# Expert weights split into two float32r parts: where it is done, where the parts are kept, and when a tile is turned back

### What is the reference?

```python
# layer-0 feed-forward: 8 experts of 512, gates of the best two (zero for the others)
h = gelu(einsum('bsd,edh->bseh', x, w1) + b1)
expert_out = einsum('bseh,ehd->bsed', h, w2) + b2
sel = take_along_axis(expert_out, top_i[..., None], axis=2)
return (top_p[..., None] * sel).sum(axis=2)
...
# layer-1 feed-forward: 8 experts of 2 x 256, no biases
h = xf @ W1[e]; gate, up = h[:, :I], h[:, I:]
eo = silu(gate) * up @ W2[e]
out = out + g[:, None] * eo
...
x = x + 0.5 * ffn0(layernorm(x)); x = x + attn0(layernorm(x)); x = x + 0.5 * ffn0(layernorm(x))
x = x + 0.5 * ffn1(layernorm(x)); x = x + attn1(layernorm(x)); x = x + 0.5 * ffn1(layernorm(x))
```

### What does the change do?

The weights of layer 0 are split once, in ffn0a: ScalarE makes the first part of four experts, GpSimd the first part of the other four (once the gates are made) and the second part of all. Each expert's two parts are written to DRAM during ffn0a and read back into `WS` at the end of attention 0. The raw weights of layer 1 are loaded during ffn0a, split by GpSimd during attention 0 by way of `STAGE1` into DRAM, and read back for ffn1a and again during attention 1 for ffn1b. The parts of one expert now lie together. The second bias of layer 0 is added within the gating on VectorE (`gated`) in place of four matmuls with `GT8` per group. `turn_back` and `finish` come one unit later, the statistics too. The first constants are loaded by ScalarE's queue, and the first statistics no longer wait for them; `b1` and `b2` come transposed from the host.

```diff
-        GT8 = at("GT8", 112, [E, T], F32)
+        STAGE1 = at("STAGE1", 88, [P, 2, 2, 2 * I1 + C1 * D], F32R)
...
-        B2 = sb("B2", [E, P])
+        B2 = sb("B2", [P, E])
...
+        parts0_dram = nc.dram_tensor("split_experts0", [P, 2, E, F0 + C0 * D], F32, kind="Internal").ap()
+        parts1_dram = nc.dram_tensor("split_experts1", [P, 2, E, 2 * I1 + C1 * D], F32, kind="Internal").ap()
...
-            n = E * width
-            return (buf[:, 0:n].rearrange("p (e f) -> p e f", e=E),
-                    buf[:, n:n + E * chunks * D].rearrange("p (e c d) -> p e c d", e=E, c=chunks))
+            both = buf[:, 0:E * (width + chunks * D)].rearrange("p (e n) -> p e n", e=E)
+            return both, both[:, :, 0:width], both[:, :, width:].rearrange("p e (c d) -> p e c d", c=chunks)
...
-        WEIGHTS_AT = 12
+        WRITE_AT, READ_AT = 8, 16
+        BY_SCALAR = 4
...
+            def write_parts0(e):
+
+                sp.wait_ge(s["ffn0a"]["ws"], e + 1)
+                sp.dma_start(parts0_dram[:, :, e, :],
+                             WS[:, :, :].rearrange("p i (e n) -> p i e n", e=E)[:, :, e, :].bitcast(F32)).then_inc(s_out0, DMA)
+
+            def read_parts0(e):
+
+                if e % 2 == 0:
+                    sp.wait_ge(s["attn0"]["pv"], len(CAUSAL) * (e // 2 + 1))
+                sp.dma_start(WS[:, :, :].rearrange("p i (e n) -> p i e n", e=E)[:, :, e, :].bitcast(F32),
+                             parts0_dram[:, :, e, :]).then_inc(s_w[e], DMA)
+
+            def unstage(e):
+
+                sp.wait_ge(s_stage, e + 1)
+                sp.dma_start(parts1_dram[:, :, e, :], STAGE1[:, e % 2, :, :].bitcast(F32)).then_inc(s_unstage[e % 2], DMA)
+
+            def read_parts1(e):
+
+                n = E * (2 * I1 + C1 * D)
+                sp.dma_start(WS[:, :, 0:n].rearrange("p i (e n) -> p i e n", e=E)[:, :, e, :].bitcast(F32),
+                             parts1_dram[:, :, e, :]).then_inc(s_w[e], DMA)
...
-                    if u == RING - 1 and FFN[L] == 0:
-                        sp.dma_start(GT8[:, :], gate_dram[n]).then_inc(s_g8, DMA)
 
             gate_rows("ffn0a")
-            spread_gates("ffn0a", 0, NU)
+            for u in range(NU):
+                spread_gates("ffn0a", u, u + 1)
+                if WRITE_AT <= u < WRITE_AT + E:
+                    write_parts0(u - WRITE_AT)
+                if READ_AT <= u < READ_AT + E:
+                    load_expert(1, a["L1_ffn_W1"], a["L1_ffn_W2"], u - READ_AT, s_w1)
             sp.wait_ge(s["attn0"]["xtps"], NQ)
             sp.dma_start(spread, a["headspread"]).then_inc(s_spread, DMA)
+            sp.wait_ge(s_out0, E * DMA)
+            for e in range(E):
+                unstage(e)
+            for e in range(E):
+                read_parts0(e)
             gate_rows("ffn0b")
-            spread_gates("ffn0b", 0, WEIGHTS_AT)
-            sp.wait_ge(s["ffn0b"]["ws"], E)
-            load_experts(1, a["L1_ffn_W1"], a["L1_ffn_W2"], [s_w1])
-            spread_gates("ffn0b", WEIGHTS_AT, NU)
+            spread_gates("ffn0b", 0, NU)
...
+            NEEDS = [(e * 3 + 2) // 8 for e in range(E)]
             for n in range(NT1):
                 max_rows(n)
+                if n >= NQ + 2 and n % NQ == 2:
+                    hg = n // NQ - 1
+                    sp.wait_ge(A["pv"], NB * NQ * (hg + 1))
+                    for e in range(E):
+                        if NEEDS[e] == hg:
+                            read_parts1(e)
...
+                    if L == "ffn0a":
+                        pe.wait_ge(q["ws"], e + 1)
+                    else:
+                        pe.wait_ge(s_w[e], LOADED[L])
...
-                        if layer == 0:
-                            pe.wait_ge(s_g8, DMA * (NF[L] + 1))
...
-                        cols, k = slice(b * P, (b + 1) * P), g * BPT + b
-                        if layer == 0:
-                            pe.matmul(PS[:, 2, cols], GT8[:, k * P:(k + 1) * P], B2[:, :], start=True, stop=False)
-                            ins = pe.matmul(PS[:, 2, cols], ACC[g % 2][:, cols], IDN[:, :], start=False, stop=True)
-                        else:
-                            ins = pe.transpose(PS[:, 2, cols], ACC[g % 2][:, cols], IDN[:, :])
+                        cols = slice(b * P, (b + 1) * P)
+                        ins = pe.transpose(PS[:, 2, cols], ACC[g % 2][:, cols], IDN[:, :])
...
-                    if u > E and u % E == 1:
+                    if u > E and u % E == 2:
...
+            early = [
+                (IDN[:, :], a["ident"]), (RW0[:, :], a["rw0"]), (RB0[:, :], a["rb0"].partition_broadcast(P)),
+                (IO8[:, :], a["order8"].partition_broadcast(P)), (B1[:, :, :], a["b1t"]), (B2[:, :], a["b2t"]),
+                (LATE, a["late"]), (EXF, a["expand"]),
+            ]
+            assert len(early) == NEARLY
+            with nc.allow_non_contiguous_dma(reason="small constants"):
+                for dst, src in early:
+                    act.dma_start(dst, src).then_inc(s_early, DMA)
...
+            def first_weights(e):
+                act.wait_ge(s_w[e], 2 * DMA)
+                nc.scalar.copy(experts(WS[:, 0, :], *SHAPE[0])[0][:, e, :], experts(W, *SHAPE[0])[0][:, e, :]).then_inc(s_whi, 1)
...
+                if L == "ffn0a":
+                    for e in range(BY_SCALAR - 1):
+                        first_weights(e)
                 act.wait_ge(s_var, STAGE[L])
                 nc.scalar.activation(SD[:, :], VE[:, :], ACT.Sqrt).then_inc(s_sd, 1)
+                if L == "ffn0a":
+                    first_weights(BY_SCALAR - 1)
+                if L == "ffn0b":
+                    for slot in s_unstage:
+                        act.wait_ge(slot, E // 2 * DMA)
...
+                def gated(dst, u, e):
+                    y, gates = PS[:, YBANK[e], :], GB[:, u % RING, :]
+                    if layer == 0:
+                        return v.scalar_tensor_tensor(out=dst, in0=y, scalar=B2[:, e:e + 1], in1=gates, op0=ALU.add, op1=ALU.mult)
+                    return v.tensor_tensor(dst, y, gates, ALU.mult)
...
-                        v.tensor_tensor(GY[:, :], PS[:, YBANK[e], :], GB[:, u % RING, :], ALU.mult).then_inc(q["yd"], 1)
+                        gated(GY[:, :], u, e).then_inc(q["yd"], 1)
...
-                    if u % E == 1:
+                    if u % E == 2:
                         finish(u // E - 1)
-                    if u % E == 2 and L != "ffn1b":
+                    if u % E == 3 and L != "ffn1b":
...
-            def split_experts(L):
-
-                q = s[L]
-                raws = experts(W, *SHAPE[FFN[L]])
-                parts = [experts(WS[:, i, :], *SHAPE[FFN[L]]) for i in range(2)]
-                for e in range(E):
-                    if L == "ffn0a" and e % 2 == 0:
-                        pool.wait_ge(s_w0[e // 2], 4 * DMA)
-                    if e == 1 and L in ("ffn0a", "ffn1a"):
-                        pool.wait_ge(q["xn"], NQ)
-                    if e == 2:
-                        pool.wait_ge(q["xs"], NQ)
-                    for w in range(2):
-                        src, hi, lo = raws[w][:, e], parts[0][w][:, e], parts[1][w][:, e]
-                        pool.tensor_copy(hi, src).then_inc(s_wlink, 1)
-                        first_parts[0] += 1
-                        pool.wait_ge(s_wlink, first_parts[0])
-                        ins = pool.tensor_tensor(lo, src, hi.bitcast(F32), ALU.subtract)
-                    ins.then_inc(q["ws"], 1)
-
+            raw0, raw1 = experts(W, *SHAPE[0])[0], experts(W, *SHAPE[1])[0]
+            first, second = (experts(WS[:, i, :], *SHAPE[0])[0] for i in range(2))
+
+            for e in range(BY_SCALAR):
+                pool.wait_ge(s_whi, e + 1)
+                pool.tensor_tensor(second[:, e, :], raw0[:, e, :], first[:, e, :].bitcast(F32), ALU.subtract).then_inc(s["ffn0a"]["ws"], 1)
             pool.wait_ge(s_early, DMA * NEARLY)
             pool.tensor_copy(EX[:, :, :].rearrange("p i n -> p (i n)"), EXF)
             pool.tensor_scalar(MASK[:, 0, :], IDN[:, :], OUT_OF_SIGHT, None, ALU.mult).then_inc(s_mask, 1)
             pool.tensor_copy(MASK[:, 1, :], LATE).then_inc(s_mask, 1)
-            split_experts("ffn0a")
+            pool.wait_ge(s_gate, 1)
+            for e in range(BY_SCALAR, E):
+                pool.wait_ge(s_w[e], 2 * DMA)
+                pool.tensor_copy(first[:, e, :], raw0[:, e, :]).then_inc(s_wlink, 1)
+                pool.wait_ge(s_wlink, e - BY_SCALAR + 1)
+                pool.tensor_tensor(second[:, e, :], raw0[:, e, :], first[:, e, :].bitcast(F32), ALU.subtract).then_inc(s["ffn0a"]["ws"], 1)
             pool.wait_ge(s["ffn0a"]["o"], NU)
             ones_column("attn0")
-            pool.wait_ge(s["attn0"]["pv"], len(CAUSAL) * NHG)
-            split_experts("ffn0b")
-            pool.wait_ge(s["ffn0b"]["o"], NU)
+            pool.wait_ge(s["attn0"]["ye"], len(LATER))
             pool.wait_ge(s_w1, 2 * E * DMA)
-            split_experts("ffn1a")
```

(114 more changed lines are left out.)

### What did one profiled run look like?

How to read it: one execution, slowest core, us unless ns; L and a number is a source line. 1 busy time by engine, 2 the same in 40 slices (tenths; PEclk the granted TensorE clock), 3 DMA queues, 4 the chain that set the end, 5 groups by cost and what they waited for, 6 DMA issues and landing times.

```text
span 1974.0 us, 31351 instructions
## 1 busy us (share of the span) xinstructions
PE 1814.7 (92%) x11940; PEld 1046.2 (53%) x11940; DVE 1348.4 (68%) x2440; ACT 1351.2 (68%) x1802; POOL 117.9 (6%) x137
## 2 busy tenths in 40 slices
PE   5899979999998899987996999999999999997798
PEld 4678733333333677766783544444444444435686
DVE  6766652200002766667997899999999999934788
ACT  4777635888987677754553387887788778785454
POOL 5100000000001500022000000000000000003100
PEclk9999985999998799979997599999999999998999
DMA  5311000000000141102210000000000000000222
GB/s 133 67 43 38 27 11 1 1 1 1 1 1 1 27 121 43 38 11 55 65 54 0 1 2 2 2 2 2 2 2 2 2 3 2 2 2 1 69 62 64
DMA packets 39314, 47.57 MB, mean 24 GB/s; under 512 B 8569, under 2 KB 19969, under 8 KB 39169
## 3 DMA queue, kind: packets, MB, share of 16 engines
q1 hardware_dynamic: 39184, 45.74, 8.4%
HBM read 44.15 MB, written 1.57 MB: 23 GB/s over the span
## 4 chain that ended last, share of the span: by engine, by line
PE 46%; DVE 27%; issue 15%; ACT 9%; DMA 1%; DVEq 1%; SPq 0%; ACTq 0%
DVE PM L1144 15%; PE PS L367 10%; PE PS L380 8%; PE PS L522 7%; PE PS L509 7%; ACT XN L758 3%; DVE HS L949 3%; ACT HS L749 2%; PE PS L607 2%; PE PS L531 2%; PE PS L423 2%; PE PS L513 1%; PE PS L345 1%; DVE OS L972 1%; ACT SCR L820 1%
## 5 line engine op out<-in xcount | busy, mean ns | idle before, releaser
L1144 DVE TENSOR_REDUCE PM<-PS 128x1 f32<-128x512 f32 x1024 | 619.8, 679 | 16.4 <-PE PS L607 11.2
L820 ACT ACTIVATE SCR<-PS 128x1024 f32<-128x1024 f32 x512 | 522.8, 1024 | 140.2 <-PE PS L509 139.8
L509 PE MATMUL PS<-STK,STK 32*128 32x512 f32 (+1 forms) x1664 | 397.2, 490 | 6.7 <-ACT SCR L811 3.8
L367 PE MATMUL PS<-XS,WS 128*128 128x512 f32 x1536 | 386.4, 402 | 8.3 <-DVE XN L945 5.1
L607 PE MATMUL PS<-STK,STK 32*128 32x512 f32 x1024 | 382.9, 515 | 9.2 <-DVE PM L1144 4.0
L367 PEld LDWEIGHTS PS<-XS,WS 128*128 128x128 f32 x1536 | 298.6, 195 | 76.2 <-DVE XN L945 7.6
L531 PE MATMUL PS<-SCR,VA 128*32 128x256 f32 (+1 forms) x4096 | 327.1, 391 | 12.4 <-DVE OS L1096 9.6
L949 DVE TENSOR_TENSOR HS<-XN,HS 128x512 fp32r<-128x512 f32 x384 | 268.2, 716 | 95.7 <-ACT HS L749 90.5
L380 PE MATMUL PS<-HS,WS 128*128 128x512 f32 x1152 | 303.6, 410 | 30.2 <-DVE HS L949 22.5
L509 PEld LDWEIGHTS PS<-STK,STK 32*128 32x128 f32 x1664 | 156.2, 186 | 324.2 <-issue 194.9
L749 ACT CAST HS<-XN 128x512 fp32r<-128x512 f32 x384 | 231.2, 622 | 109.1 <-DVE XN L945 108.8
(11 more groups left out here) (127 smaller groups left out, 1030.1 us busy)
## 6 DMA issues: line engine op xcount, KB each, us to landing
GB<-gate_rows SPq DMA_DIRECT2D x128, 256.0 KB, 3.2
W<-in_L_ffn_w SPq DMA_DIRECT2D x16, 256.0 KB, 5.8
W<-in_L_ffn_W SPq DMA_DIRECT2D x8, 256.0 KB, 4.4
W<-in_L_ffn_W SPq DMA_DIRECT2D x8, 128.0 KB, 4.7
out<-X SPq DMA_DIRECT2D x4, 256.0 KB, 3.7
WA<-in_wa SPq DMA_DIRECT2D x2, 256.0 KB, 4.0
XN<-in_headspread SPq DMA_DIRECT2D x1, 512.0 KB, 3.1
STK<-max_rows SPq DMA_DIRECT2D x32, 8.0 KB
```

Of the source, the lines that this page charges most:

```text
L367: ins = pe.matmul(PS[:, 4 + c, :], wa[x][:, e, c * P:(c + 1) * P], XS[:, y, g * QT:(g + 1) * QT], start=(i == 0), stop=(i == 2))
L509: ins = pe.matmul(PS[:, bank + i, 0:width], STK[1][rows(j), hg, kb * P:(kb + 1) * P], STK[0][rows(j), hg, q0:q0 + width], start=True, stop ...
L820: nc.scalar.activation(prob[:, k % 2, 2 * part:2 * part + 2, :], PS[:, 2 * part:2 * part + 2, :], ACT.Exp, scale=SCALE1).then_inc(q["ex"], 1)
L1144: v.tensor_reduce(PM[:, (k % HG) * BPT + quarter, i:i + 1], PS[:, 5 + turn[1] % 3, :], AX_X, ALU.max).then_inc(q["mused"], 1)
```

### What were the times without the change?

| | before |
|---|---|
| median of 3 runs | 1969.68 us |
| profiled execution, its own time | 1975.86 us |
| its span | 1974.0 us |
| TensorE matmul busy (PE) | 1814.7 us, 92% |
| VectorE busy (DVE) | 1348.4 us, 68% |
| ScalarE busy (ACT) | 1351.2 us, 68% |
| GpSimd busy (POOL) | 117.9 us, 6% |
| bytes moved by the DMA queues | 47.57 MB, mean 24 GB/s |

### What was expected?

TensorE was taken to bound both layer-0 feed-forward stages, with VectorE's routing chain setting when gates are ready. Terms: 39 + 5 + 3 + 27 = 74 us, giving 1896 us, range 1870 to 1926.

### Did it help?

New time over old: 0.9619, so faster.

The changed kernel takes 1896.06 us (median of four runs, 1895.22 to 1896.32) against 1971.52 us (1967.65 to 1973.40): ratio 0.9619, 95% interval 0.9602 to 0.9636. The forecast was 1896 us.

The account below looks back on a forecast made before the run.

Parts of the forecast that it names:

- Layer-0 boundaries: At the six layer-0 group boundaries, the later turn-back and dropped bias matmuls gain 6.5 us each, 39 us, if the clock stays up.
- The reason given for the clock: At layer-0 boundaries the granted clock falls after the 1.4 us wait; a block of 12 takes 4.05 instead of 2.72 us.
- Layer-1 boundaries: At the six layer-1 group boundaries only 0.85 us of waiting each can be gained; six make 5 us.
- Final turn-backs: The two final turn-backs give 3 us.
- Splitting: In all four feed-forward stages, VectorE's routing chain without GpSimd's load, plus earlier statistics, gains 27 us.
- The 15 us forecast for the three later feed-forward stages: Without GpSimd's splitting load on VectorE's routing chain, each of the three later feed-forward stages gains 5 us.
- The 12 us forecast for the first: In the first feed-forward stage, 9 us without the splitting load and 3 us for an earlier start of the statistics.
- The way to the other side: Gate rows queue behind 8 MB written, 6 MB read (35, 27 us); clock drops; near 1985 us; slower by over 0.3%: 0.03.
- The gated product: On VectorE, the gated product with a bias should cost what the plain one costs.

### Why was the prediction right, and which of its steps were not?

The main cause of the 75.5 us is the group boundaries, where TensorE turns the sum of eight experts back to tokens on the partitions. With the turn-back a unit later and the second bias added by VectorE within the gating, and the weights still split as before, the kernel took 1919.17 us against 1971.26: 52 us of the gain. The rest, 23 us between the medians and 21.6 us between the profiled executions, is GpSimd's splitting taken away from beside VectorE in the three later feed-forward stages: with that work put back, its results used by nobody, the changed kernel took 1917.93 us instead of 1896.06. The stage figures below are differences of single profiled executions; for the boundaries they add up to 58 us where the medians have 52, so each carries an uncertainty of some us.

- **Layer-0 boundaries, 39 us forecast.** Measured 41.1 us (20.3 in the first stage, 20.8 in ffn0b), 6.8 to 6.9 us a boundary: the group read in the traces went from 51.5 us to 44.0, its boundary from 8 us to 0.5. The size was right, though the forecast's own parts (1.4 of waiting, 5.1 for eight small matmuls less 0.6 to 0.9 for four transposes, 1.3 for the slowed block) make 6.9 to 7.2 us and it counted 6.5. The reason given for the clock was wrong. The forecast said that the granted clock falls after the 1.4 us of waiting for the group's last add. With the later turn-back alone that wait was gone, and the clock still fell (0.84 from 102 to 108 us, the block of 12 behind it 4.58 us instead of 3.01) at four of six boundaries. With the bias matmuls alone taken out the wait stayed at 1.41 us, and the clock stayed up at all six. What the clock falls behind is the row of eight small float32 matmuls, 3.3 us long at the full clock; four transposes, 0.6 us, don't do it, with the wait or without it. The wait is not shown to be harmless ahead of the eight: with both, in the kernel before, the clock fell at all six. Which property of the row counts, its length, its 8-row matmuls or its kind, stays open. The Trainium skill, "TensorE: Matmul & The Clock Gate", Part 1, says that the gate goes by how busy the array has been of late; here matmuls without a gap between them were not enough to keep the clock up.
- **The parts don't add.** In the two layer-0 stages the later turn-back alone brings 17.5 us and the bias within the gating alone 29.3; together 41.1, not 46.8. The clock's share can be won only once.
- **Layer-1 boundaries, 5 us forecast.** Measured 10.0 us. The term was mis-sized: it counted only the wait of 0.85 us, while a boundary had cost TensorE 1.5 us (units of 4.08 us, one of 5.6) and costs 0.5 now. From one turn-back to the next it was 34.16 us and is 33.12, which makes 6.2 us for six. And the wait was 0.85 us at four of the six only; at the first boundary of each stage it was 1.95 us, another 2.2 us in all. TensorE's timeline of the kernel before has it so:

```profile
942.39 0.63 PE L404 MATMUL PS<-IDN,OS 128*128 128x128 f32 x4 [1.95 <-DVE OS L972]
```

  From the last 16 logit matmuls of a layer-1 stage to its last turn-back the two boundary edits gain 3.8 us in ffn1a and 4.6 in ffn1b, which is those 8.4 us; the remaining 1.6 us lies between the two stages, and its cause is open.
- **Final turn-backs, 3 us forecast.** Measured about 7 us (3.2 in the stretch of attention 0, which holds the first of them, and 3.8 at ffn0b's end). Nothing overlaps the last turn-back of a stage: eight matmuls took 4.0 us at the end of ffn0a and 4.5 at that of ffn0b, since the clock fell in the midst of them (a pair of rows went from 0.49 us to 0.80), and four transposes take 0.6.
- **Splitting, 27 us forecast.** Measured 21.6 us, by another distribution. The mechanism was right: GpSimd slows VectorE's routing chain. The 15 us forecast for the three later feed-forward stages were 21. The 12 us forecast for the first (9 for the routing chain, 3 for earlier statistics) were 0.5, and this is the step that failed. The gates are ready 7.6 us earlier (49.1 against 56.7 us), but the splitting of four experts now runs behind them, in wider pieces, and stretches nine second parts to 1.95 us each; with those experts given copies of the others' parts instead of being split, the kernel took 1887.89 us, 8 us less. The statistics do start 3.0 us earlier, but ScalarE first rounds three experts and loads a table, so its square root comes at 16.27 us as before (16.28), and two small VectorE operations behind it take 2.0 and 2.3 us beside GpSimd's subtractions.
- **The way to the other side** was that gate rows queue behind the 8 MB written and the 6 MB read, at 235 GB/s. That didn't happen: in the stretch from 90 to 100 us the queues moved 350 GB/s while TensorE was busy for all 10.00 us. Gate rows landed in 3.2 us (median of the whole kernel), as before, in 3.5 us instead of 3.1 while the parts were written, and VectorE waited for them 7.9 us in all, 8.4 before. The window of the changed kernel:

```profile
90.00:100.00 10.00, 10.00 (x46) 8.29 (x45) 6.82 (x12) 8.68 (x16) 0.00 (x0) 1.00 0.95 350
```

- **The gated product** was said to cost what the plain one costs; it takes 746 ns instead of 684. In layer 0 VectorE has room for that: it was busy for 6.82 of the 10 us above.

The sum of the terms was 74 us; the profiled executions differ by 79.7, the medians by 75.5, as the execution profiled before the change was 4.3 us above its median. That the forecast time was met to the microsecond is partly luck: a term 12 us too large in the first stage stood against four that were too small by 17 us together.

### What carries over to other kernels?

Look at how much longer a unit of TensorE's takes at the seams between tiles, not only at the wait that the profile names: a seam of small matmuls cost 8 us here, its wait only 1.4. A helper engine that is off the chain is not free when it shares time with the engine that is on it; compare the mean of one operation with the helper busy and idle (here 1.95 us against 0.67 for a second part). Moving such work within the first stage only moved the loss here (12 us forecast, 0.5 measured); moved into attention 0, where VectorE is mostly idle (busy for 83 of 401 us before), it cost nothing that shows (397.9 us with it, 398.0 without).

### What did the runs show of the hardware?

- The granted clock fell behind eight back-to-back float32 matmuls of 128 columns (four of them with 8 rows) without any wait, at four of six places (0.84 in the 6 us around the first), and at none of six behind a wait of 1.41 us with four transposes. Which of their properties does it, their number, their rows or their type, was not tried.
- GpSimd slowed VectorE operations of 128x512 with two inputs in SBUF (0.69 us to 1.3 with pieces of 512 elements, to 1.95 with pieces of 1024) and didn't slow those with one of their inputs in PSUM (0.65 us). The Trainium skill, "GPSIMD Engine Reference", section 1, states this contention for VectorE instructions with two SBUF inputs; the trace agrees. In ffn0a the stretching with the wider pieces ate nearly all that the earlier gates had won; the same work in narrower pieces was not tried there.
- Attention 0 lasted 401.1 us in one profiled execution and 390.5 in another with the same work (clock 0.89 and 0.92), and 398.0 and 386.0 in two that both have the shorter turn-back (0.90 and 0.93). Whole times of two kernels can differ by that alone, 11 to 12 us here, and a comparison stage by stage shows it.
